# Attention loop in half steps of two key tiles, value products of 256 columns

**Profile.** The page is one execution under the profiler, slowest core; times in us unless marked ns, Lnnn a source line. Parts: engine busy times, 40 slices in busy tenths (PEclk is TensorE's granted clock), DMA queues, the critical chain, the costliest instruction groups (busy, mean ns, idle before and its releaser), DMA issues.

```text
span 452.2 us, 7124 instructions; the slowest of 8 cores (443.1 to 452.2 us)
## 1 busy us (share of the span) xinstructions
PE 401.3 (89%) x2494; PEld 132.4 (29%) x2494; DVE 357.4 (79%) x448; ACT 340.8 (75%) x676; POOL 170.8 (38%) x371
## 2 busy tenths in 40 slices
PE   2989099989899999999999999999999999998865
PEld 3645056222222222222222222222222222232153
DVE  4776577888599999999998899978999999982145
ACT  2572313788688888888888888888888888888823
POOL 6482004013243232222222225431666666624143
PEclk9999579899699999999999999999999999999988
DMA  7966751299900002022200000000000000001001
GB/s 183 279 162 169 212 126 39 43 166 162 156 1 3 0 3 71 10 45 44 46 0 3 2 1 2 1 2 2 1 2 1 3 2 0 2 1 34 15 1 46
DMA packets 18619, 23.09 MB, mean 51 GB/s; under 512 B 3064, under 2 KB 15608, under 8 KB 18584
## 3 DMA queue, kind: packets, MB, share of 16 engines
q1 hardware_dynamic: 18584, 22.64, 22.8%
HBM read 15.99 MB, written 5.77 MB: 48 GB/s over the span
## 4 chain that ended last, share of the span: by engine, by line
PE 60%; ACT 15%; SPq 8%; DMA 6%; DVE 5%; issue 4%; POOL 1%; POOLq 0%; ACTq 0%; DVEq 0%
PE o_ps L1045 27%; PE ring_ps L1035 19%; ACT probs L862 12%; PE s_ps L1021 5%; PE ring_ps L1059 4%; PE ring_ps L496 3%; DMA q_rest<-maxrows 3%; DVE halfmax L899 2%; DMA k_rows<-rows 2%; SPq L200 2%; SPq L177 2%; ACT out_t L842 2%; DMA k_first<-rows 1%; SPq L213 1%; SPq L172 1%
## 5 line engine op out<-in xcount | busy, mean ns | idle before, releaser
L899 DVE TENSOR_REDUCE halfmax<-s_ps 128x1 f32<-128x1024 f32 x256 | 301.1, 1219 | 45.2 <-PE s_ps L1021 42.2
L862 ACT ACTIVATE probs<-ring_ps 128x512 f32<-128x512 f32 x512 | 265.0, 607 | 26.6 <-PE ring_ps L1035 26.5
L1035 PE MATMUL ring_ps<-q_rest,k_rest 50*128 50x512 f16 x480 | 149.4, 386 | 18.8 <-ACT probs L862 9.7
L1045 PE MATMUL o_ps<-probs,v_all 128*32 128x512 f32 x1024 | 138.4, 613 | 0.1
L1021 PE MATMUL s_ps<-k_rest,q_rest 48*128 48x512 f16 x480 | 129.4, 388 | 1.0 <-DVE halfmax L899 0.8
L1035 PEld LDWEIGHTS ring_ps<-q_rest,k_rest 50*128 50x128 f16 x480 | 36.3, 94 | 166.6 <-ACT probs L862 108.0
L697 POOL TENSOR_TENSOR osum<-osum 128x136 f32<-128x136 f32 x31 | 13.1, 423 | 74.1 <-ACT osum L848 74.1
L688 POOL TENSOR_SCALAR maxscaled<-negmax 128x4 f32<-128x4 f32 x32 | 7.2, 225 | 86.9 <-DVE negmax L904 86.9
L705 POOL TENSOR_TENSOR onorm<-osum,rden 128x64 f32<-128x64 f32 x31 | 9.1, 293 | 71.5 <-DVE rden L908 70.8
L1021 PEld LDWEIGHTS s_ps<-k_rest,q_rest 48*128 48x128 f16 x480 | 25.6, 94 | 26.3 <-DVE halfmax L899 23.7
L1045 PEld LDWEIGHTS o_ps<-probs,v_all 128*32 128x32 f32 x1024 | 20.2, 108 | 30.7 <-issue 27.6
(11 more groups left out here) (135 smaller groups left out, 333.8 us busy)
## 6 DMA issues: line engine op xcount, KB each, us to landing
k_rest<-k_rows SPq DMA_DIRECT2D x6, 768.0 KB, 11.6
k_rows<-rows SPq DMA_DIRECT2D x4, 768.0 KB, 5.4
q_rest<-q_rows SPq DMA_DIRECT2D x6, 240.0 KB, 4.2
q_rest<-q_rows SPq DMA_DIRECT2D x6, 192.0 KB, 14.6
x_own<-in_x SPq DMA_DIRECT2D x2, 512.0 KB, 6.4
a_x_other<-in_x SPq DMA_DIRECT2D x2, 512.0 KB, 10.9
a_wmod<-in_wmod SPq DMA_DIRECT2D x1, 1024.0 KB, 15.1
out<-x_own SPq DMA_DIRECT2D x4, 256.0 KB, 2.2
```

The costliest lines, as they stand in the source:

```text
L862: nc.scalar.activation(probs[g % 2][:, i], bank("score", g, i)[:], ACT.Exp, scale=HD ** -0.5).then_inc(ring_emptied, 1)
L899: nc.vector.tensor_reduce(halfmax[u % 2][:, t, half:half + 1], s_ps[half][:], axis=AX.X, op=ALU.max).then_inc(rows_maxed, 1)
L1035: nc.tensor.matmul(to[:], keys(h)[at, kt * P:(kt + 1) * P], queries(u)[at, :], start=True, stop=True).then_inc(ring_filled, 1)
L1045: done = nc.tensor.matmul(o_ps[i * VW:(i + 1) * VW, :], s.v_all[:, h, T * r + i, :], probs[g % 2][:, i], start=r == 0, stop=r == T - 1)
```

**Starting point.**

- time, median of 3 runs: 457.63 us (457.26 to 465.8)
- time of the profiled execution: 453.98 us
- its span on the slowest core (core 3): 452.2 us
- TensorE busy: 401.3 us (89%)
- VectorE busy: 357.4 us (79%)
- ScalarE busy: 340.8 us (75%)
- GpSimd busy: 170.8 us (38%)
- mean granted TensorE clock, core 3: 0.962

**Reference program.**

```python
h = layernorm(x) * (1 + ca) + sa          # x: 4 x 2048 x 256
xq, xk, xv = h @ wq.T + bq, h @ wk.T + bk, h @ wv.T + bv   # 16 heads of 16
q, k = rope(xq), rope(xk)
attn = softmax(q k^T / sqrt(16))          # per head, 2048 x 2048
x = x + ga * (attn @ v)
h = layernorm(x) * (1 + cb) + sb
s = h @ Win + bin                         # 64 values a token
g = sum over 16 of relu(s * W1 + b1) * W2, + b2
x = x + gb * (g @ Wout + bout)
```

**Change tried.** A unit is walked in eight half steps ("pairs") of two key tiles instead of four steps of four. Each half step issues two scores, with one of the two row products of the step between them, and the value products of two half steps before. These have 256 columns: for each of the two key tiles one product for each half of the queries, so that the four column groups hold key parity and query half in place of four key tiles. The output of a unit is therefore 128 x 256 instead of 128 x 512, has two transposes instead of four, and two parts to add instead of four. The copy out of the accumulator stands between the two exponentials of half step 1, the transpose of the maxima behind half step 3, and the transposes of the output behind half step 4.

```diff
 VW = 32
 UNITS = OWN_CH * H
 STEPS = UNITS * T
+PAIRS = 2 * STEPS
+UNIT_PAIRS = 2 * T
+HALF_CHUNK = CHUNK // 2
 LEAD = 7
 RING = 3
 PAIR_ROWS = ROWS // HF
...
             ("value", 9), ("value", 10), ("row", 6), ("value", 11), ("value", 12), ("value", 13), ("value", 14), ("value", 15))
 
 
+COPY_OUT_PAIR, MAX_PAIR, OUT_PAIR = 1, 3, 4
+
+
 def ring_order():
 
     order = [what for what in PROLOGUE if what[0] != "row"]
-    for g in range(STEPS):
-        u, r = divmod(g, T)
-        order += [("score", g, i) for i in range(T)]
-        if r == 1 and u + 1 < UNITS:
+    for p in range(PAIRS):
+        u, part = divmod(p, UNIT_PAIRS)
+        order += [("score", p, j) for j in range(2)]
+        if part == MAX_PAIR and u + 1 < UNITS:
             order.append(("max", u + 1))
-        if r == 1 and u >= 1:
+        if part == OUT_PAIR and u >= 1:
             order.append(("out", u - 1))
-        order += FFN_RING.get(g, [])
+        if p % 2 == 1:
+            order += FFN_RING.get(p // 2, [])
     order.append(("out", UNITS - 1))
     return {what: n for n, what in enumerate(order)}
 
...
         maxscaled = sb("maxscaled", [P, T])
         maxparts = [sb(f"maxparts{n}", [P, PARTS, T], F16) for n in range(2)]
         maxrows = [sb(f"maxrows{n}", [PARTS * T, P], F16) for n in range(2)]
-        out_t = sb("out_t", [P, CHUNK])
-        osum4 = sb("osum4", [P, T, T, HD + 1])
-        osum2 = sb("osum2", [P, T, 2, HD + 1])
+        out_t = sb("out_t", [P, HALF_CHUNK])
+        osum4 = sb("osum4", [P, 2, 2, 2, HD + 1])
         osum = sb("osum", [P, T, HD + 1])
         rden = sb("rden", [P, T])
         onorm = sb("onorm", [P, T, HD])
...
             c, h = chunk_head(u)
             q = s.q_first[:, 0] if h == 0 else q_rest[:, h - 1]
             return q[:, c * CHUNK:(c + 1) * CHUNK]
+
+        def pair_probs(p):
+            return probs[p // 2 % 2][:, p % 2 * 2:p % 2 * 2 + 2]
 
         def late_relu(u):
             return relu_late[u // 8][:, u % 8]
...
             def sum_quarters(u):
 
                 pool.wait_ge(ring_emptied, entry["out", u] + 1)
-                nc.gpsimd.tensor_tensor(osum2[:], osum4[:, :, 0:2], osum4[:, :, 2:4], ALU.add).then_inc(osum2_done, 1)
-                pool.wait_ge(osum2_done, u + 1)
-                nc.gpsimd.tensor_tensor(osum[:], osum2[:, :, 0], osum2[:, :, 1], ALU.add).then_inc(summed, 1)
+                nc.gpsimd.tensor_tensor(osum[:].rearrange("p (h b) d -> p b h d", h=2), osum4[:, :, 0], osum4[:, :, 1], ALU.add).then_inc(summed, 1)
 
             def finish(u):
 
...
                 nc.scalar.copy(maxrows[u % 2][:], bank("max", u)[:].bitcast(F16)[0:PARTS * T, 0:P]).then_inc(ring_emptied, 1)
 
             def copy_out(u):
-                act.wait_ge(pv_done, T * (u + 1))
-                nc.scalar.copy(out_t[:], o_ps[:]).then_inc(out_copied, 1)
+                act.wait_ge(pv_done, UNIT_PAIRS * (u + 1))
+                nc.scalar.copy(out_t[:], o_ps[:, 0:HALF_CHUNK]).then_inc(out_copied, 1)
 
             def take_out(u):
                 act.wait_ge(ring_filled, entry["out", u] + 1)
                 if u >= 1:
-                    act.wait_ge(osum2_done, u)
-                nc.scalar.copy(osum4[:], bank("out", u)[:].rearrange("p (t k d) -> p t k d", t=T, d=VW)[:, :, :, 0:HD + 1]
-                               ).then_inc(ring_emptied, 1)
+                    act.wait_ge(summed, u)
+                nc.scalar.copy(osum4[:].rearrange("p b j h d -> p (b j h) d"),
+                               bank("out", u)[:, 0:2 * P].rearrange("p (k d) -> p k d", d=VW)[:, :, 0:HD + 1]).then_inc(ring_emptied, 1)
 
             for what, n in PROLOGUE:
                 if what == "value":
                     take_values(n)
                 elif what == "max":
                     copy_max(n)
-            for g in range(STEPS):
-                u, r = divmod(g, T)
-                if g >= 2:
-                    act.wait_ge(pv_done, g - 1)
-                for i in range(T):
-                    act.wait_ge(ring_filled, entry["score", g, i] + 1)
-                    nc.scalar.activation(probs[g % 2][:, i], bank("score", g, i)[:], ACT.Exp, scale=HD ** -0.5).then_inc(ring_emptied, 1)
-                if r == 0 and u >= 1:
-                    copy_out(u - 1)
-                if r == 1 and u + 1 < UNITS:
+            for p in range(PAIRS):
+                u, part = divmod(p, UNIT_PAIRS)
+                if p >= 4:
+                    act.wait_ge(pv_done, p - 3)
+                for j in range(2):
+                    act.wait_ge(ring_filled, entry["score", p, j] + 1)
+                    nc.scalar.activation(pair_probs(p)[:, j], bank("score", p, j)[:], ACT.Exp, scale=HD ** -0.5).then_inc(ring_emptied, 1)
+                    if part == COPY_OUT_PAIR and j == 0 and u >= 1:
+                        copy_out(u - 1)
+                if part == MAX_PAIR and u + 1 < UNITS:
                     copy_max(u + 1)
-                if r == 1 and u >= 1:
+                if part == OUT_PAIR and u >= 1:
                     take_out(u - 1)
-                for what in FFN_RING.get(g, []):
+                for what in FFN_RING.get(p // 2, []) if p % 2 == 1 else []:
                     act.wait_ge(ring_filled, entry[what] + 1)
                     if what[0] == "ht":
                         kc = what[1]
...
             def value(n):
                 project_values(nc, s, free_bank("value", n), (n,)).then_inc(ring_filled, 1)
 
-            def score(g, i):
-
-                u, r = divmod(g, T)
+            def score(p, j):
+
+                u, part = divmod(p, UNIT_PAIRS)
                 _, h = chunk_head(u)
-                kt = T * r + i
-                at = slice(BASES[i % 2], BASES[i % 2] + AUG)
-                to = free_bank("score", g, i)
+                kt = 2 * part + j
+                at = slice(BASES[j], BASES[j] + AUG)
+                to = free_bank("score", p, j)
                 nc.tensor.matmul(to[:], keys(h)[at, kt * P:(kt + 1) * P], queries(u)[at, :], start=True, stop=True).then_inc(ring_filled, 1)
 
-            def pv(g):
-
-                u, r = divmod(g, T)
+            def pv(p):
+
+                u, part = divmod(p, UNIT_PAIRS)
                 _, h = chunk_head(u)
-                pe.wait_ge(ring_emptied, entry["score", g, T - 1] + 1)
-                if r == 0 and u >= 1:
+                pe.wait_ge(ring_emptied, entry["score", p, 1] + 1)
+                if part == 0 and u >= 1:
                     pe.wait_ge(out_copied, u)
-                for i in range(T):
-                    done = nc.tensor.matmul(o_ps[i * VW:(i + 1) * VW, :], s.v_all[:, h, T * r + i, :], probs[g % 2][:, i],
-                                            start=r == 0, stop=r == T - 1)
+                for j in range(2):
+                    for half in range(2):
+                        to = (2 * j + half) * VW
+                        done = nc.tensor.matmul(o_ps[to:to + VW, 0:HALF_CHUNK], s.v_all[:, h, 2 * part + j, :],
+                                                pair_probs(p)[:, j, half * HALF_CHUNK:(half + 1) * HALF_CHUNK],
+                                                start=part == 0, stop=part == UNIT_PAIRS - 1)
                 done.then_inc(pv_done, 1)
 
             def turn_max(u):
...
             def turn_out(u):
                 pe.wait_ge(out_copied, u + 1)
                 to = free_bank("out", u)
-                for t in range(T):
-                    done = nc.tensor.transpose(to[:, t * P:(t + 1) * P], out_t[:, t * P:(t + 1) * P], s.ident[:])
+                for b in range(2):
+                    done = nc.tensor.transpose(to[:, b * P:(b + 1) * P], out_t[:, b * P:(b + 1) * P], s.ident[:])
                 done.then_inc(ring_filled, 1)
 
             def turn_xn(to, kc):
...
                     value(n)
                 else:
                     turn_max(n)
-            for g in range(STEPS):
-                u, r = divmod(g, T)
-                ahead = g + LEAD < STEPS
-                if r == 0:
+            for p in range(PAIRS):
+                u, part = divmod(p, UNIT_PAIRS)
+                if part == 0:
                     pe.wait_ge(max_loaded[u % 2], MLOADS * (u // 2 + 1))
                     if u <= 1:
                         pe.wait_ge(s.units_loaded[u], 16 * len(BASES))
 
-                score(g, 0)
-                if ahead:
-                    row(g + LEAD, 0)
-                score(g, 1)
-                score(g, 2)
-                if ahead:
-                    row(g + LEAD, 1)
-                score(g, 3)
-                if g >= 1:
-                    pv(g - 1)
-                if r == 1 and u + 1 < UNITS:
+                score(p, 0)
+                if p // 2 + LEAD < STEPS:
+                    row(p // 2 + LEAD, p % 2)
+                score(p, 1)
+                if p >= 2:
+                    pv(p - 2)
+                if part == MAX_PAIR and u + 1 < UNITS:
                     turn_max(u + 1)
-                if r == 1 and u >= 1:
```

(20 more changed lines are left out.)

**Outcome.** Change in run time: -4.8%.

The changed kernel takes 436.86 us (433.66 to 441.03) where the kernel before takes 457.75 us (457.26 to 465.8); the ratio is 0.952, with a 95% interval of 0.945 to 0.960. The kernel became about 4.8% faster.

A forecast was written before the change was run, and what follows sets the result against it. VectorE's row maxima were to set the pace: near 10.1 us a unit, 10.3 with ScalarE waits, against 10.57 before. Saving 0.3 to 0.5 us over 31 units gives 9 to 15 us, so 445 us, range 435 to 458.

The forecast's parts named there:

- a loop through ScalarE: Ordinary attention step: ScalarE idles 0.38 us before four exponentials of 2.07 us, and TensorE's last score waits for a bank.
- TensorE's half step: Attention loop after the change: scores, wait and half-size values cost TensorE 1.1 us a half step, 2.2 us a step.
- The price of twice as many matmuls: TensorE filling and draining: 0.3 us a half step instead of 0.15, step 2.6 us, about 470 us; chance of slower 0.14.
- VectorE as the new pace: Changed attention loop: VectorE's eight maxima of 1,219 ns with small operations set the pace, near 10.1 us a unit without stalls.
- The saving of two transposes: Output transposes on TensorE: removing two of four, which take 0.59 us, saves 0.3 us a unit.
- The shorter copy: Output handling of a unit: the change about halves both output copies; no time was given for it.
- Stalls at the copies and transposes: Changed attention loop: ScalarE still waiting there makes a unit near 10.3 us instead of 10.1.
- The ends of the program: Program before and after the attention units: claimed not to change.

**Why the prediction was right, and where its steps were off.**

- **What held the loop before.** A unit is one head with 512 queries, four steps or eight half steps. The prediction read the ordinary step of 2.45 us as a loop through ScalarE: four value products (1.00 us) run while ScalarE finishes the banks it has, falls idle for 0.38 us, and TensorE's last score then waits for a bank that the first exponential frees. This was right. With the exponentials of the kernel before cut to half their columns and all of TensorE's work kept, a unit fell from 10.57 to 9.84 us and the time to 433.45 us. TensorE was busy for 57.5 of the 60 us from 180 to 240 us (96%), and still had room. The Trainium skill states in "Perfetto Trace Analysis", section "Identifying the Most-Contended Engine", that matmul busy time is not a good measure of how close TensorE is to its roofline. This trace agrees: a unit got 0.73 us shorter with the same matmuls. What the prediction left out is that VectorE was close behind ScalarE: TensorE's loads waited for the maxima 30 times (8.3 us) between 130 and 240 us, and with the short exponentials 33 times (14.9 us), now as the last wait of the step.
- **The main cause of the gain.** Two parts of the change share it about equally: the value products in half steps, which end ScalarE's idle time, and the output of half the size. In the traces a unit went from 10.57 to 9.83 us. The half steps alone, with the output copied and transposed at its old size, gave a unit of 10.25 us (447.28 us in the profiled execution, ratio to the kernel before 0.983). The smaller output alone, in full steps, gave 10.23 us (444.25 and 444.69 us). 31 units of 0.74 us are 22.9 us, and the span fell by 20.3 us. The half steps let ScalarE work on under value groups of half the length: an ordinary step went from 2.45 to 2.22 us, the gap of 0.38 us ahead of its exponentials is gone, and between 130 and 240 us no load waits for VectorE any more. The smaller output takes two transposes and half of both copies out of the two steps that were longest.
- **TensorE's half step** was put at 1.1 us from a gap of 0.23 us between pairs, 0.3 us until the values start and 0.55 us for the values. It measured 1.11 us (0.23, 0.31 and 0.57), and stayed 1.11 us with the work of ScalarE and VectorE cut down.
- **The price of twice as many matmuls**, the way in which the kernel could have become slower, didn't come: eight products of 256 columns in full steps took 1.07 us like the four of 512, and the step stayed at 2.46 us. In half steps the values took 0.57 us where half of 1.00 is 0.50. The prediction's own working of this case doesn't close: it set 0.3 us a half step against 0.15, where its sum had 0.05 us of filling, and 0.15 us more in each of two half steps of 1.1 us make a step of 2.5 us, not 2.6. The four column groups run side by side: in the kernel before four recorded products start within 0.03 us (250.17 to 250.20) and the next four about 0.45 us later. The Trainium skill states in "TensorEngine Tiling (Array Packing)", section "Key Properties", that different tiles can load weights and multiply in parallel, and these starts agree.
- **The step that failed: VectorE as the new pace.** The prediction said that VectorE's eight maxima of 1,219 ns take 10.0 us with the small operations and would set the pace, 10.1 us a unit without stalls and 10.3 with ScalarE's. The unit measured 9.83 us, and TensorE set it: its chain has no instruction of another engine from 170 to 240 us. The mean of one instruction is not its pitch. Three maxima in a row take 3.49 us in the changed kernel and start 1.14 us apart, because the next starts before the last has ended in the record. The eight fill 9.28 us (3.47, 3.49 and 2.32) and not 9.75, with the small operations 9.40 us, and VectorE is idle for the other 0.42 us, waiting for TensorE. The row that the prediction used said so already: 268.2 us busy for 228 maxima is 1.18 us each. VectorE is still close: 9.40 of 9.83 us. This mis-sized term made the gain 9 to 15 us in the forecast where it was 21 us; the time of 436.86 us lay within the range of 435 to 458 us, 8 us below the forecast of 445 and 2 us from the range's end, so it was the width of the range that held it and not the pace forecast.
- **The saving of two transposes** was put at 0.3 us a unit; in the chain four took 0.59 us and two take 0.37 us, so it was 0.22 us. The shorter copy, for which the prediction's sum had no term of its own, gave as much again: with half steps and the old copy TensorE waited for it, and its half step took 1.44 us instead of 1.22.
- **Stalls at the copies and transposes.** The forecast allowed 0.2 us a unit for ScalarE there. With the exponentials and the maxima of the changed kernel shortened, the unit fell from 9.83 to 9.39 us, 0.11 us in the half step behind the copy and 0.33 us in the one with the transpose of the maxima. So about 0.44 us a unit is still waiting, and in the trace it is for ScalarE. Shorter exponentials alone could hardly give more than that, as VectorE needs 9.40 us (an estimate from the rows above; the two were cut together).
- **The ends of the program** were to stay as they were. The last copy of the output to the end took 0.9 us less; ahead of the first copy the cores differ by more (86.2 to 95.0 us before, 87.3 to 91.8 us after) than any change there.

**What to carry to other kernels.**

When an engine that works in program order issues one long group, look at how much work the buffers in flight hold for its neighbour. Here three banks of 0.52 us exponentials didn't cover 1.0 us of value products and the scores around them (ScalarE idled 0.38 us); halving the group ended the gap without a further bank. Whether a fourth bank would have done it too wasn't tried. When a group is packed side by side by tile, split it by another index as well (here by query half), so that the shorter group still fills all four column groups. Take an engine's floor from a row with several instructions in sequence, or from busy time divided by count, not from the mean duration of one: here 1.14 to 1.18 us against 1.22. And after a wait is removed, look for the one that was hidden behind it: with short exponentials VectorE's maxima held the old loop at 9.84 us a unit.

**What was not expected of the hardware.**

The granted clock of TensorE fell to half on core 3 of the changed kernel near 262 us, in the middle of a busy loop. From 240 to 280 us its mean was 0.91 on cores 0 and 3, 0.96 on cores 1, 4, 6 and 7 and 1.00 on cores 2 and 5; in the kernel before it was 1.00 there on every core. The windows of core 3 in the changed kernel (busy of PE, PEld, DVE, ACT, POOL, then granted clock, DMA share, GB/s):

```profile
240.00:262.00 22.00, 20.57 (x209) 5.72 (x208) 21.06 (x34) 19.38 (x40) 4.04 (x15) 1.00 0.01 2
262.00:269.00 7.00, 7.00 (x42) 1.15 (x41) 4.68 (x5) 3.58 (x8) 4.29 (x6) 0.51 0.01 4
269.00:280.00 11.00, 10.96 (x116) 2.99 (x114) 10.29 (x11) 10.28 (x22) 4.61 (x11) 1.00 0.01 2
```

Ahead of it TensorE had stood still for 1.34 us behind the statistics of the feed-forward part, which VectorE puts between the maxima:

```profile
260.71 0.39 PE L1028 MATMUL s_ps<-k_rest,q_rest 48*128 48x512 f16 x2 [1.34 <-DVE halfmax L905]
```

From the chain of the same stretch, at the lower of the two levels (1.2 GHz) the half steps took 1.98 us (263.35 to 265.32) instead of 1.11:

```profile
263.35 1.01 PE o_ps L1054 x8
...
265.32 1.01 PE o_ps L1054 x8
...
267.30 1.01 PE o_ps L1054 x8
```

Four half steps from 261.25 us on took 7.80 us, the same four on core 2 4.89 us, so the low clock cost 2.9 us. Between the copies of the output cores 0 and 3 gained 16.3 and 16.8 us by the change, cores 2 and 5 20.2 and 20.6 us. It isn't an effect that follows every such gap: core 2 of the same execution idled for the same 1.34 us and kept its clock at 1.00. What decides it stays open. The other part of the loop's shortfall is early: the chain of the changed kernel waits 7.78, 4.30 and 6.04 us for the maxima's DMA at 94, 110 and 120 us, that of the kernel before 5.53 and 6.14 us at 96 and 108 us. Whether the faster loop reaches those transfers too soon wasn't tried.
